# A graph-network layer on one Trainium2 core: four output banks filled with the bias by copies, edge rows in rings of eight, edge output moved ahead on TensorE

## The chip, the cores and the metric

The kernel runs on one core of one Trainium2 chip. The metric is the device time of one execution in microseconds (us), as a median over several runs. The core has TensorE (matrix multiply and transpose, results into PSUM banks), VectorE (DVE in the rows), ScalarE (ACT), GpSimd (POOL) and SyncE (SP). Each works through its own program in order and waits on semaphores for the others. In the rows, PE is TensorE's matrix part and PEld its loading of weights.

## The reference, cut to what matters

There are 100,000 nodes with 128 features and 25,000 edges with 64 features, all float32; `dst` is sorted.

```python
h = relu(layernorm(x))                                  # rows of 128
m_in = concat([h[src], edge_attr_64], axis=1)
messages = relu(m_in @ msg_w1 + msg_b1) @ msg_w2 + msg_b2
aggregated = segment_sum(messages, dst, num_segments=100000)
u = relu(concat([h, aggregated], axis=1) @ upd_w1 + upd_b1)
out = x + u @ upd_w2 + upd_b2
```

## The kernel before, in words

Nodes are taken in 49 groups of 2048 rows (`G`, `GN`): 128 partitions by 16 tiles (`T`) of 128 features. Each group also takes 512 edges (`GE`): four tiles of gathered source rows (`xs`) and four of gathered destination rows (`xd`). Every engine has a function `group(i, k)` that is called for g = 0 to 48 and writes out its order by hand; no scheduler is involved.

A group's nodes go through in four quarters of 512. Normalised tiles `y` are transposed by TensorE into bank `bT` (line 938), ScalarE applies relu into `hT` (L556), TensorE multiplies by `U1a` into `bP0` (`update`, L947), ScalarE applies bias and relu into `uT` (`evac_u`, L619), TensorE multiplies by `U2` into an output bank (`output`, L960), and VectorE adds the bank to the rows of `xin` (`add_out`, L852). Quarters 0 and 2 use bank `bO0`, quarters 1 and 3 use `bO1`. The last bias, `c2`, must be in a bank before the four products of `output` add to it. For quarter 0 a copy by VectorE puts it there (`seed`, L766), for quarter 1 a copy by ScalarE (L650), and for quarters 2 and 3 a small matmul (`bias`, L954).

The edges run beside this: gathered rows are normalised by ScalarE into `ys` and `yd` (L574), transposed, multiplied (lines 997 to 1016) and summed along the sorted destinations by a scan on VectorE (L876). ScalarE turns the scan into `ueT` (L667), and TensorE multiplies it into bank `bE` (`update_edges`). VectorE adds `bE` to `xd` (L903). SyncE stores these rows to a spare table (`keep_rows`), and GpSimd scatters them over the output rows.

The normalisation of group g + 1 is prepared within group g. VectorE takes statistics (L699) and a chain of small steps gives mean, `rstd` and `shift`; its middle step is a square root on ScalarE (L589), which stands behind quarter 2's `evac_u`. `ys` needs `shift`, and on ScalarE quarter 3's `evac_u` stands behind the four `ys` tiles:

```python
norm_edges(1 - s, (k + 1) % R, range(0, C))   # L671: four ys tiles, after shift
evac_u(g, 3)                                  # L672: uT3, for output(bO[1], uT[3])
norm_edges(1 - s, (k + 1) % R, range(C, NE))  # L674: two yd tiles
```

GpSimd gathers two groups ahead (`AHEAD`) into rings of four buffers (`R`): per group eight gathers (L501) and four scatters (L506).

Of the kernel before, what the change touches and what calls it, by code (L numbers as in the profile page):

```python
# [6 lines left out]
def bass_preln_gnn(  # L7
# [33 lines left out]
    ACT = mybir.ActivationFunctionType  # L41
# [16 lines left out]
    AHEAD = 2  # L58
    assert 2 * DE == P and C == 4 and T == 16 and 8 < TV < 12
    assert G == -(-EDGES // GE) and LAST % R == 0  # L60
# [10 lines left out]
    LN = 12  # L71
# [8 lines left out]
    with ctx:  # L80
# [41 lines left out]
        xs = [sb(f"xs{s}", [P, C, D]) for s in range(R)]  # L122
        xd = [sb(f"xd{s}", [P, C, D]) for s in range(R)]
# [11 lines left out]
        st_sum, st_dif = sb("st_sum", [P, NT]), sb("st_dif", [P, NT])  # L135
# [41 lines left out]
        s_src = [sem(f"s_src{s}") for s in range(R)]  # L177
        s_store = [sem(f"s_store{s}") for s in range(R)]
        s_keep = [sem(f"s_keep{s}") for s in range(R)]
        s_scat = [sem(f"s_scat{s}") for s in range(R)]  # L180
# [51 lines left out]
        def filled(i, k, slots):  # L232

            return (R // slots) * i + k // slots + 1

        def landed(g):

            return 2 * C * 16 * (g // R + 1) - (C * 16 if g % R == 0 else 0)
# [21 lines left out]
        def _(sp):  # L260
# [84 lines left out]
            def step(i, k):  # L345
                g = R * i + k
                static = isinstance(g, int)
                if not static or g > 0:
                    keep_rows(g - 1, (k - 1) % R)
                if not static or g + 3 <= LAST:  # L350
                    if not static or g > 0:
                        sp.wait_ge(s_store[(k - 1) % R], 16 * filled(i, k - 1, R))
                    load_x(NODE_LAST if static and g + 3 == LAST else (g + 3) * GN, (k + 3) % R)
                if not static or g + 2 <= LAST:
                    sp.wait_ge(p_ea, g + 1)
                    sp.wait_ge(v_run, g + 1)
                    load_mask(g + 2, k % 2)
                    load_attr(EDGE_LAST if static and g + 2 == LAST else (g + 2) * GE, k % 2)
                sp.wait_ge(v_out, Q * (g + 1))
                sp.dma_start(node_rows(out, g * GN), xin[k % R][:, :, :]).then_inc(s_store[k % R], 16)  # L360

            def last_step():

                k = LAST % R
                last_before = (LAST - 1) % R
                keep_rows(LAST - 1, last_before)
                sp.wait_ge(s_store[last_before], 16 * filled(0, LAST - 1, R))
                for q in range(Q):
                    sp.wait_ge(v_out, Q * LAST + q + 1)
                    sp.dma_start(node_rows(out, NODE_LAST)[:, 4 * q:4 * q + 4, :],  # L370
                                 xin[k][:, 4 * q:4 * q + 4, :]).then_inc(s_store[k], 16)

            for k in range(R):
                step(0, k)
            with sp.Fori(1, LAST // R - 1) as i:
                for k in range(R):
                    step(i, k)
            for k in range(R):
                step(LAST // R - 1, k)
            last_step()  # L380
            for k in range(R):
                sp.wait_ge(s_keep[k], 16 * (LAST // R))
                sp.wait_ge(s_store[k], 16 * (LAST // R + Q * (k == 0)))
# [3 lines left out]
        def _(pool):  # L387
# [111 lines left out]
            def gather(n, t, g):  # L499
                for c in range(C):  # L500
                    pool.indirect_dma_start(t[:, c, :], None, x,  # L501
                                            bass.IndirectOffsetOnAxis(in_idx[:, g, n, c:c + 1], 0)).then_inc(s_src[g % R], 16)

            def scatter(g, table):
                for c in range(C):
                    pool.indirect_dma_start(out, bass.IndirectOffsetOnAxis(table[:, g, c:c + 1], 0), xd[g % R][:, c, :], None,  # L506
                                            bounds_check=NODES - 1, oob_is_err=False).then_inc(s_scat[g % R], 16)

            pool.wait_ge(s_in_idx, 2)

            for g in range(G):
                n, old = g + AHEAD, g + AHEAD - R
                if n < G:
                    if old >= 0:
                        pool.wait_ge(s_ye, 2 * old + 1)
                    gather(0, xs[n % R], n)
                    if old >= 0:
                        pool.wait_ge(s_scat[n % R], 16 * C * (old // R + 1))
                        pool.wait_ge(s_keep[n % R], 16 * (old // R + 1))
                    gather(1, xd[n % R], n)  # L520
# [8 lines left out]
            for k in range(R):  # L529
                pool.wait_ge(s_scat[k], 16 * C * (LAST // R))  # L530

            with pool.If(late != 0):
                pool.wait_ge(s_store[LAST % R], 16 * (LAST // R + Q))
                for k in range(R):
                    pool.wait_ge(s_keep[k], 16 * (LAST // R))
# [14 lines left out]
            pool.wait_ge(s_scat[LAST % R], 16 * C * (LAST // R + 1))  # L550
# [3 lines left out]
        def _(act):  # L554
# [15 lines left out]
            def norm_edges(s, r, js):  # L570

                for j in js:
                    t, tile, k = (xs[r], ys, j) if j < C else (xd[r], yd, j - C)
# [13 lines left out]
            def root(chain, j=slice(0, NT)):  # L587
                act.wait_ge(s_ln, LN * chain + 6)
                nc.scalar.activation(st_root[:, j], st_v[:, j], ACT.Sqrt).then_inc(s_root, 1)  # L589
# [21 lines left out]
            norm_edges(0, 0, range(C))  # L611
# [10 lines left out]
            def group(i, k):  # L622
# [13 lines left out]
                if g == 0:  # L636
                    act.wait_ge(s_ln, 2 * LN)
                    norm_edges(0, 0, range(C, NE))
                norm_edges(s, k % R, range(NE, 2 * C))
# [29 lines left out]
                if more:  # L669
                    act.wait_ge(s_ln, LN * (g + 3))  # L670
                    norm_edges(1 - s, (k + 1) % R, range(0, C))  # L671
                evac_u(g, 3)  # L672
                if more:
                    norm_edges(1 - s, (k + 1) % R, range(C, NE))  # L674
# [9 lines left out]
        def _(dve):  # L684
# [10 lines left out]
            def stats(r, js):  # L695

                for j in js:
                    t, k = (xin[r], j) if j < T else (xs[r], j - T) if j < T + C else (xd[r], j - T - C)
# [18 lines left out]
            def ln_variance(chain, s, j=slice(0, NT)):  # L717
# [11 lines left out]
                dve.wait_ge(s_ln, n + 4)  # L729
# [8 lines left out]
            def ln_newton1(chain, j=slice(0, NT)):  # L738
                dve.wait_ge(s_ln, LN * chain + 7)
# [3 lines left out]
            def ln_newton2(chain, j=slice(0, NT)):  # L743
                dve.wait_ge(s_ln, LN * chain + 8)
                V_.tensor_tensor(out=st_q[:, j], in0=st_dd[:, j], in1=st_v[:, j], op=ALU.mult).then_inc(s_ln, 1)

            def ln_rstd(chain, s, j=slice(0, NT), steps=1):
                dve.wait_ge(s_ln, LN * chain + 9)
# [3 lines left out]
            def ln_starts(chain, s, g):  # L752
                dve.wait_ge(s_ln, LN * chain + 10)
# [4 lines left out]
            def ln_shift(chain, s, j=slice(0, NT)):  # L758
                dve.wait_ge(s_ln, LN * chain + 11)
# [94 lines left out]
            def group(i, k):  # L854
                g, s = R * i + k, k % 2
                more = not isinstance(g, int) or g < LAST
                if more:
# [3 lines left out]
                    stats(nxt, range(T)).then_inc(s_tiles_stats, 1)  # L861
                    dve.wait_ge(s_src[nxt], landed(g + 1))
                    stats(nxt, range(T, NT)).then_inc(s_tiles_stats, 1)
# [4 lines left out]
                if more:  # L868
                    ln_variance(g + 2, 1 - s)

# [14 lines left out]
                if more:  # L885
# [16 lines left out]
                o = xd[k % R][:, :, :]  # L902
# [11 lines left out]
        def _(pe):  # L914
# [61 lines left out]
            def group(i, k):  # L976
# [31 lines left out]
                wait(pe, v_seed, g)  # L1008
# [18 lines left out]
                wait(pe, a_seed, g)  # L1027
# [54 lines left out]
```

## Time and profile before

| | |
|---|---|
| median of 3 runs | 795.09 us (794.38 to 796.0) |
| the profiled execution | 794.61 us, span 792.8 us |
| TensorE busy | 760.4 us (96%) |
| VectorE busy | 679.9 us (86%) |
| ScalarE busy | 662.5 us (84%) |
| GpSimd busy | 572.1 us (72%) |
| DMA | 166.00 MB, mean 209 GB/s |

The profile is of one execution. The span runs from its first to its last instruction. Busy time is a sum over stages; what a group waits for is seen in the timeline of one group, since groups 1 to 47 repeat each other. In a timeline row the columns are the start, the time, the engine, the line, the operation with the tile written and the tiles read, and how many instructions are merged; in brackets stands the idle time of the engine ahead of it and what ended it. Matmuls overlap, so the time that one takes of TensorE is the distance to the next start, not its own length.

### The profile page before, as it was taken

How to read it: one execution, taken by the hardware profiler on the slowest of the kernel's cores; microseconds unless marked ns; L12 is line 12 of the kernel's file. 1: busy time of each engine (PE TensorE's matmuls, PEld its weight loads, DVE VectorE, ACT ScalarE, POOL GpSimd, SP SyncE). 2: the span in 40 equal slices, each digit the busy share in tenths (PEclk: the TensorE clock that was granted, in tenths of full speed). 3: DMA queues.
4: the chain of work that ended last, by engine and by line, in shares of the span. 5: the costliest groups of instructions: out<-in, count | busy, mean ns of one | idle time of the engine just before them, and what ended most of it. 6: DMA issues, size and time to landing. Idle time of an engine off the chain costs nothing.

```text
span 792.8 us, 15433 instructions
## 1 busy us (share of the span) xinstructions
PE 760.4 (96%) x4340; PEld 551.9 (70%) x4340; DVE 679.9 (86%) x2585; ACT 662.5 (84%) x1483; POOL 572.1 (72%) x599
## 2 busy tenths in 40 slices
PE   2899999999999999999999999999999999999992
PEld 1577777677767777776777776777677677767771
DVE  6889899889889988988998998898899889889951
ACT  4778888888988888898888888898888888988880
POOL 6767777777777777777777777777777777777432
PEclk9999999999999999999999999999999999999997
DMA  6547666665666676666566666657666665765521
GB/s 188 191 165 243 221 188 227 228 212 193 238 232 194 236 235 206 205 231 232 193 246 236 198 220 235 225 191 246 235 197 232 235 216 198 238 237 194 180 102 55
DMA packets 75262, 166.00 MB, mean 209 GB/s; under 512 B 39405, under 2 KB 46853, under 8 KB 62765
## 3 DMA queue, kind: packets, MB, share of 16 engines
q1 hardware_dynamic: 54924, 128.53, 46.4%
q0 software_dynamic: 18816, 36.12, 14.6%
q8 instruction: 35, 0.57, 0.3%
q10 hardware_dynamic: 1440, 0.40, 0.3%
q14 instruction: 47, 0.38, 0.2%
HBM read 90.59 MB, written 76.86 MB: 211 GB/s over the span
## 4 chain that ended last, share of the span: by engine, by line
PE 94%; DVE 2%; ACT 1%; DMA 1%; issue 1%; POOL 0%; ACTq 0%; POOLq 0%; DVEq 0%
PE bO L960 22%; PE bP L947 22%; PE bT L938 17%; PE bE L960 5%; PE bP L997 5%; PE bM L1016 5%; PE bP L1000 5%; PE bM L1014 5%; PE bO L954 3%; PE bM L938 1%; PE bE L954 1%; PE bM L1012 1%; DMA b<-in_L_gnn_msg_b_dram 1%; DVE st L699 1%; POOL out_dram L506 0%
## 5 line engine op out<-in xcount | busy, mean ns | idle before, releaser
L506 POOL DMA_INDIRECT out_dram<-xd,row_idx x192 | 191.4, 997 | 82.5 <-issue 58.8
L501 POOL DMA_INDIRECT xs<-in_x_dram,in_idx x188 | 182.5, 970 | 57.3 <-issue 57.0
L501 POOL DMA_INDIRECT xd<-in_x_dram,in_idx x188 | 177.6, 945 | 57.3 <-issue 52.4
L960 PEld LDWEIGHTS bO<-U,uT 128*128 128x128 f32 x1568 | 195.2, 192 | 31.1 <-issue 23.7
L960 PE MATMUL bO<-U,uT 128*128 128x128 f32 x1568 | 209.1, 276 | 0.0
L947 PE MATMUL bP<-hT,U1a 128*128 128x512 f32 x392 | 205.2, 605 | 2.6 <-ACT hT L556 2.6
L619 ACT ACTIVATE uT<-bP,c 128x512 f32<-128x512 f32 x196 | 133.8, 683 | 54.9 <-PE bP L947 54.9
L852 DVE TENSOR_TENSOR xin<-bO,xin 128x512 f32<-128x512 f32 x196 | 134.2, 685 | 33.6 <-PE bO L960 33.6
L561 ACT ACTIVATE y<-xin,shift,rstd 128x128 f32<-128x128 f32 x344 | 159.9, 494 | 0.0
L699 DVE BATCH_NORM_STATS2 st<-xin 128x6 f32<-128x128 f32 x784 | 155.9, 276 | 2.6 <-DMA xin<-in_x_dram 2.6
L769 DVE TENSOR_SCALAR y<-xin,mean,rstd 128x128 f32<-128x128 f32 x440 | 128.9, 360 | 5.1
L938 PE MATMUL bT<-ident,y 128*128 128x128 f32 x784 | 122.2, 279 | 4.4 <-DVE y L769 4.4
L556 ACT ACTIVATE hT<-bT 128x512 f32<-128x512 f32 x196 | 115.2, 588 | 2.2 <-PE bT L938 2.2
L574 ACT ACTIVATE ys<-xs,shift,rstd 128x128 f32<-128x128 f32 x196 | 80.8, 482 | 39.5 <-DVE shift L760 39.5
L938 PEld LDWEIGHTS bT<-ident,y 128*128 128x128 f32 x784 | 89.9, 142 | 34.2 <-issue 25.7
L947 PEld LDWEIGHTS bP<-hT,U1a 128*128 128x128 f32 x392 | 66.9, 190 | 63.3 <-issue 63.3
L574 ACT ACTIVATE yd<-xd,shift,rstd 128x128 f32<-128x128 f32 x196 | 85.5, 490 | 0.0
L876 DVE TENSOR_TENSOR_SCAN run<-mask,run,bM 128x512 f32<-128x512 bf16 x49 | 62.7, 1279 | 24.5 <-PE bM L1016 24.5
L960 PEld LDWEIGHTS bE<-U,ueT 128*128 128x128 f32 x392 | 51.5, 192 | 1.9
L960 PE MATMUL bE<-U,ueT 128*128 128x128 f32 x392 | 51.7, 275 | 0.0
L997 PE MATMUL bP<-eaT,W1b 128*128 128x256 f32 x196 | 50.4, 380 | 0.0
L1016 PE MATMUL bM<-hdT,U1a 128*128 128x512 f32 x98 | 50.0, 592 | 0.0
(109 smaller groups left out, 922.4 us busy)
## 6 DMA issues: line engine op xcount, KB each, us to landing
xin<-in_x_dram SPq DMA_DIRECT2D x49, 1024.0 KB
out_dram<-xin SPq DMA_DIRECT2D x48, 1024.0 KB, 4.3
erow_dram<-xd SPq DMA_DIRECT2D x48, 256.0 KB
ea<-in_edge_attr_dram SPq DMA_DIRECT2D x49, 128.0 KB
mask<-mask_dram SPq DMA_DIRECT2D x49, 128.0 KB, 3.2
out_dram<-xd,row_idx POOLq DMA_INDIRECT x192
xs<-in_x_dram,in_idx POOLq DMA_INDIRECT x188
xd<-in_x_dram,in_idx POOLq DMA_INDIRECT x188
```

What stands on the lines that cost most here:

```text
L501: pool.indirect_dma_start(t[:, c, :], None, x, bass.IndirectOffsetOnAxis(in_idx[:, g, n, c:c + 1], 0)).then_inc(s_src[g % R], 16)
L506: pool.indirect_dma_start(out, bass.IndirectOffsetOnAxis(table[:, g, c:c + 1], 0), xd[g % R][:, c, :], None, bounds_check=NODES - 1, oob_i ...
L556: return nc.scalar.activation(o, i, ACT.Relu, scale=SQD)
L561: last = nc.scalar.activation(y[s][:, j, :], xin[r][:, j, :], ACT.Identity, scale=rstd[s][:, j:j + 1], bias=shift[s][:, j:j + 1])
L574: last = nc.scalar.activation(tile[s][:, k, :], t[:, k, :], ACT.Identity, scale=rstd[s][:, T + j:T + j + 1], bias=shift[s][:, T + j:T + j ...
L619: nc.scalar.activation(uT[k][:, :, :].rearrange("d c p -> d (c p)"), bP[0][:, :], ACT.Relu, bias=c1[:, 0:1]).then_inc(a_u, 1)
L699: last = nc.vector.bn_stats(st[:, j, :], t[:, k, :])
L769: return V_.tensor_scalar(y[s][:, k, :], xin[r][:, k, :], mean[s][:, k:k + 1], rstd[s][:, k:k + 1], ALU.subtract, ALU.mult)
L852: V_.tensor_tensor(out=o, in0=bO[q % 2][:, :], in1=o, op=ALU.add).then_inc(v_out, 1)
L938: last = nc.tensor.transpose(bank[:, k * P:(k + 1) * P], t, ident[:, :])
L947: mm(bP[0][:, :], U1a[:, :], h[:, :], start=True, stop=True).then_inc(p_pre, 1)
L960: last = mm(bank[:, c * D:(c + 1) * D], u[:, c, :], U2[:, :], start=False, stop=c == 3, skip_group_check=seeded)
```

## The change

Quarters 2 and 3 get their bias by copies too: VectorE fills `bO0` a second time in each group (`seed(g, 2)`, between the variance steps and the scan), and ScalarE fills `bO1` a second time, directly behind `evac_u(g, 3)`. The two bias matmuls of a group go (group 0 keeps its first two). VectorE adds quarter 1's output ahead of the `y` tiles 2 and 3. TensorE computes the edge output ahead of the transposes of the next group's quarter 0. The chain of small normalisation steps loses one (the mean now comes from one step, and `st_sum` goes). The gathered rows lie in rings of eight (`RE`) and GpSimd gathers four groups ahead (`EDGE_AHEAD`).

```diff
+    RE, EDGE_AHEAD = 8, 4
...
-    LN = 12
+    LN = 11
...
-        xs = [sb(f"xs{s}", [P, C, D]) for s in range(R)]
-        xd = [sb(f"xd{s}", [P, C, D]) for s in range(R)]
+        xs = [sb(f"xs{s}", [P, C, D]) for s in range(RE)]
+        xd = [sb(f"xd{s}", [P, C, D]) for s in range(RE)]
...
+            for n in range(AHEAD, EDGE_AHEAD):
+                gather(0, xs[n], n)
+                gather(1, xd[n], n)
             for g in range(G):
-                n, old = g + AHEAD, g + AHEAD - R
+                n, old = g + EDGE_AHEAD, g + EDGE_AHEAD - RE
...
                 evac_u(g, 3)
+                act.wait_ge(v_out, Q * g + 2)
+                nc.scalar.activation(quad_of(bO[1]), c2_quad, ACT.Copy).then_inc(a_seed, 1)
                 if more:
-                    norm_edges(1 - s, (k + 1) % R, range(C, NE))
+                    norm_edges(g + 1, range(C, NE))
...
-                V_.tensor_tensor(out=st_sum[:, j], in0=st[:, j, 1], in1=st[:, j, 4], op=ALU.add).then_inc(s_ln, 1)
...
+                V_.scalar_tensor_tensor(out=mean[s][:, j], in0=st_dif[:, j], scalar=0.5, in1=st[:, j, 4],
+                                        op0=ALU.mult, op1=ALU.add).then_inc(s_ln, 1)
...
-                V_.tensor_scalar(mean[s][:, j], st_sum[:, j], 0.5, None, ALU.mult).then_inc(s_ln, 1)
...
                 if more:
                     ln_variance(g + 2, 1 - s)
+                seed(g, 2)
...
-                    norm(g + 1, (k + 1) % R, 0, 2)
                 add_out(g, k % R, 1)
                 if more:
+                    norm(g + 1, (k + 1) % R, 0, 2)
...
-                    seed(g + 1, 0)
+                    seed(g, 4)
...
-                pe.wait_ge(v_out, Q * g + 1)
-                bias(bO[0], g)
+                pe.wait_ge(v_seed, 2 * g + 1)
                 pe.wait_ge(a_u, Q * g + 3)
                 update(g, 3, hT[1])
-                output(bO[0], uT[2], False).then_inc(p_out, 1)
-                if more:
-                    pe.wait_ge(s_y, (Q - 1) * g + 4)
-                    transposed(bT[0], quarter(1 - s, 0)).then_inc(p_hT, 1)
+                output(bO[0], uT[2]).then_inc(p_out, 1)
...
                 if more:
                     update_edges()
-                pe.wait_ge(v_out, Q * g + 2)
-                bias(bO[1], g)
+                    pe.wait_ge(s_y, (Q - 1) * g + 4)
+                    transposed(bT[0], quarter(1 - s, 0)).then_inc(p_hT, 1)
+                pe.wait_ge(a_seed, 2 * g + 1)
                 pe.wait_ge(a_u, Q * g + 4)
-                output(bO[1], uT[3], False).then_inc(p_out, 1)
+                output(bO[1], uT[3]).then_inc(p_out, 1)
```

On ScalarE, group 1 from quarter 2's `uT2` on, before (the number behind a name is that of the buffer):

```order
L619 ACTIVATE uT2<-bP0,c1 128x512
L589 ACTIVATE st_root<-st_v 128x24
L556 ACTIVATE hT1<-bT1 128x512
L667 ACTIVATE ueT<-run1,c1 128x512
L574 ACTIVATE ys0<-xs2,shift0,rstd0 128x128 x4
L619 ACTIVATE uT3<-bP0,c1 128x512
L574 ACTIVATE yd0<-xd2,shift0,rstd0 128x128 x2
L556 ACTIVATE hT0<-bT0 128x512
```

and the same stretch now:

```order
L625 ACTIVATE uT2<-bP0,c1 128x512
L595 ACTIVATE st_root<-st_v 128x24
L561 ACTIVATE hT1<-bT1 128x512
L673 ACTIVATE ueT<-run1,c1 128x512
L580 ACTIVATE ys0<-xs2,shift0,rstd0 128x128 x4
L625 ACTIVATE uT3<-bP0,c1 128x512
L680 ACTIVATE bO1<-c2 128x512
L580 ACTIVATE yd0<-xd2,shift0,rstd0 128x128 x2
```

The copy into `bO1` has come in between `uT3` and the `yd` tiles. On TensorE, the same group from quarter 1's output on, before:

```order
L960 MATMUL bO1<-U2,uT1 128x128 x4
L954 MATMUL bO0<-bias_parts,ones_b 128x512
L947 MATMUL bP0<-hT1,U1a 128x512
L960 MATMUL bO0<-U2,uT2 128x128 x4
L938 MATMUL bT0<-ident,y0 128x128 x4
L954 MATMUL bE<-bias_parts,ones_b 128x512
L960 MATMUL bE<-U2,ueT 128x128 x4
L954 MATMUL bO1<-bias_parts,ones_b 128x512
L960 MATMUL bO1<-U2,uT3 128x128 x4
```

and now:

```order
L969 MATMUL bO1<-U2,uT1 128x128 x4
L956 MATMUL bP0<-hT1,U1a 128x512
L969 MATMUL bO0<-U2,uT2 128x128 x4
L963 MATMUL bE<-bias_parts,ones_b 128x512
L969 MATMUL bE<-U2,ueT 128x128 x4
L947 MATMUL bT0<-ident,y0 128x128 x4
L969 MATMUL bO1<-U2,uT3 128x128 x4
```

The two bias matmuls on `bO0` and `bO1` are gone, and the transposes of the next group's `y0` have moved behind the edge output.

## Rows read from the trace of the kernel before

**Rows 1.** The page's first part: busy time, share of the span, instructions.

```profile
PE 760.4 (96%) x4340; PEld 551.9 (70%) x4340; DVE 679.9 (86%) x2585; ACT 662.5 (84%) x1483; POOL 572.1 (72%) x599
```

**Rows 2.** The chain that ended last, share of the span by engine.

```profile
PE 94%; DVE 2%; ACT 1%; DMA 1%; issue 1%; POOL 0%; ACTq 0%; POOLq 0%; DVEq 0%
```

**Rows 3.** TensorE's timeline of one group, columns as told above.

```profile
403.52 1.02 PE L947 MATMUL bP<-hT,U1a 128*128 128x512 f32 x2
...
405.71 0.38 PE L954 MATMUL bO<-bias_parts,ones_b 128*128 128x512 bf16 x1
406.01 1.10 PE L947 MATMUL bP<-hT,U1a 128*128 128x512 f32 x2
...
409.40 0.38 PE L954 MATMUL bO<-bias_parts,ones_b 128*128 128x512 bf16 x1
409.62 1.08 PE L960 MATMUL bO<-U,uT 128*128 128x128 f32 x8
...
418.84 1.02 PE L947 MATMUL bP<-hT,U1a 128*128 128x512 f32 x2
```

**Rows 4.** TensorE's weight loads in the same group.

```profile
409.30 0.10 PEld L954 LDWEIGHTS bO<-bias_parts,ones_b 128*128 128x128 bf16 x1
409.54 0.97 PEld L960 LDWEIGHTS bO<-U,uT 128*128 128x128 f32 x8
```

**Rows 5.** ScalarE's timeline of the same group.

```profile
404.58 0.69 ACT L619 ACTIVATE uT<-bP,c 128x512 f32<-128x512 f32 x1 [1.10 <-PE bP L947]
...
405.28 0.59 ACT L556 ACTIVATE hT<-bT 128x512 f32<-128x512 f32 x1
...
407.27 1.65 ACT L574 ACTIVATE ys<-xs,shift,rstd 128x128 f32<-128x128 f32 x4 [0.80 <-DVE shift L760]
408.83 0.67 ACT L619 ACTIVATE uT<-bP,c 128x512 f32<-128x512 f32 x1
409.40 0.87 ACT L574 ACTIVATE yd<-xd,shift,rstd 128x128 f32<-128x128 f32 x2
...
417.77 0.61 ACT L650 ACTIVATE bO<-c 128x512 f32<-128x512 f32 x1
418.30 0.50 ACT L561 ACTIVATE y<-xin,shift,rstd 128x128 f32<-128x128 f32 x1
```

**Rows 6.** VectorE's timeline of the same group.

```profile
405.41 0.30 DVE L736 RECIPROCAL st_r<-st_root 128x24 f32<-128x24 f32 x1 [0.41 <-ACT st_root L589]
...
407.06 0.17 DVE L760 SCALAR_TENSOR_TENSOR shift<-mean,rstd 128x24 f32<-128x24 f32 x1
407.16 0.60 DVE L769 TENSOR_SCALAR y<-xin,mean,rstd 128x128 f32<-128x128 f32 x2
...
411.35 0.68 DVE L766 COPY bO<-c 128x512 f32<-128x512 f32 x1
...
417.20 0.69 DVE L852 TENSOR_TENSOR xin<-bO,xin 128x512 f32<-128x512 f32 x1 [0.53 <-PE bO L960]
...
418.36 0.18 DVE L730 SCALAR_TENSOR_TENSOR st_v<-st_dd,st_q 128x24 f32<-128x24 f32 x1
419.04 1.28 DVE L876 TENSOR_TENSOR_SCAN run<-mask,run,bM 128x512 f32<-128x512 bf16 x1 [0.50 <-PE bM L1016]
```

**Rows 7.** Who waited for whom: engine, line, releaser, us in total, times, longest.

```profile
ACT uT L619 <- PE bP L947: 54.9, 50, 1.7
ACT ys L574 <- DVE shift L760: 39.5, 48, 1.4
```

**Rows 8.** GpSimd's timeline: the first scatter of two successive groups.

```profile
403.24 1.02 POOL L506 DMA_INDIRECT out_dram<-xd,row_idx  x1 [0.30 <-issue]
...
418.54 1.02 POOL L506 DMA_INDIRECT out_dram<-xd,row_idx  x1 [0.30 <-issue]
```

**Rows 9.** Two stretches: busy us by engine, then granted TensorE clock, DMA share, GB/s.

```profile
36.90:40.30 3.40, 3.40 (x15) 2.83 (x14) 2.62 (x8) 2.76 (x7) 2.48 (x4) 0.50 0.42 103
...
400.00:415.32 15.32, 15.32 (x89) 11.13 (x88) 13.67 (x54) 13.38 (x31) 11.66 (x13) 1.00 0.63 220
```

More of the change, by code:

```diff
@@ L58, in bass_preln_gnn @@
     AHEAD = 2
+    RE, EDGE_AHEAD = 8, 4
     assert 2 * DE == P and C == 4 and T == 16 and 8 < TV < 12
-    assert G == -(-EDGES // GE) and LAST % R == 0
+    assert G == -(-EDGES // GE) and LAST % RE == 0 and RE % R == 0
     NODE_LAST = NODES - GN
@@ L176, in bass_preln_gnn @@
         s_mask = [sem(f"s_mask{s}") for s in range(2)]
-        s_src = [sem(f"s_src{s}") for s in range(R)]
+        s_src = [sem(f"s_src{s}") for s in range(RE)]
         s_store = [sem(f"s_store{s}") for s in range(R)]
-        s_keep = [sem(f"s_keep{s}") for s in range(R)]
-        s_scat = [sem(f"s_scat{s}") for s in range(R)]
+        s_keep = [sem(f"s_keep{s}") for s in range(RE)]
+        s_scat = [sem(f"s_scat{s}") for s in range(RE)]
         s_late, s_back = sem("s_late"), sem("s_back")
@@ L371, in last_step @@
                                  xin[k][:, 4 * q:4 * q + 4, :]).then_inc(s_store[k], 16)
-            for k in range(R):
[L374 to L382, printed above, removed]
+            for k in range(RE):
+                step(0, k)
+            with sp.Fori(1, LAST // RE - 1) as i:
+                for k in range(RE):
+                    step(i, k)
+            for k in range(RE):
+                step(LAST // RE - 1, k)
+            last_step()
+            for k in range(RE):
+                sp.wait_ge(s_keep[k], 16 * (LAST // RE))
+            for k in range(R):
                 sp.wait_ge(s_store[k], 16 * (LAST // R + Q * (k == 0)))
@@ L515, in _ @@
                         pool.wait_ge(s_ye, 2 * old + 1)
-                    gather(0, xs[n % R], n)
+                    gather(0, xs[n % RE], n)
                     if old >= 0:
-                        pool.wait_ge(s_scat[n % R], 16 * C * (old // R + 1))
-                        pool.wait_ge(s_keep[n % R], 16 * (old // R + 1))
-                    gather(1, xd[n % R], n)
+                        pool.wait_ge(s_scat[n % RE], 16 * C * (old // RE + 1))
+                        pool.wait_ge(s_keep[n % RE], 16 * (old // RE + 1))
+                    gather(1, xd[n % RE], n)
                 if g == 1:
@@ L528, in _ @@
                     scatter(g - 1, row_idx)
-            for k in range(R):
-                pool.wait_ge(s_scat[k], 16 * C * (LAST // R))
+            for k in range(RE):
+                pool.wait_ge(s_scat[k], 16 * C * (LAST // RE))
             with pool.If(late != 0):
                 pool.wait_ge(s_store[LAST % R], 16 * (LAST // R + Q))
-                for k in range(R):
-                    pool.wait_ge(s_keep[k], 16 * (LAST // R))
+                for k in range(RE):
+                    pool.wait_ge(s_keep[k], 16 * (LAST // RE))
                 with pool.Fori(0, LAST) as g:
@@ L587, in root @@
             def root(chain, j=slice(0, NT)):
-                act.wait_ge(s_ln, LN * chain + 6)
+                act.wait_ge(s_ln, LN * chain + 5)
                 nc.scalar.activation(st_root[:, j], st_v[:, j], ACT.Sqrt).then_inc(s_root, 1)
@@ L610, in _ @@
             act.wait_ge(s_ln, LN)
-            norm_edges(0, 0, range(C))
+            norm_edges(0, range(C))
             act.wait_ge(p_hT, 1)
@@ L637, in group @@
                     act.wait_ge(s_ln, 2 * LN)
-                    norm_edges(0, 0, range(C, NE))
-                norm_edges(s, k % R, range(NE, 2 * C))
+                    norm_edges(0, range(C, NE))
+                norm_edges(g, range(NE, 2 * C))
                 norm_tiles(s, k % R, range(T - 4, T - 3))
@@ L670, in group @@
                     act.wait_ge(s_ln, LN * (g + 3))
-                    norm_edges(1 - s, (k + 1) % R, range(0, C))
+                    norm_edges(g + 1, range(0, C))
                 evac_u(g, 3)
+                act.wait_ge(v_out, Q * g + 2)
+                nc.scalar.activation(quad_of(bO[1]), c2_quad, ACT.Copy).then_inc(a_seed, 1)
                 if more:
-                    norm_edges(1 - s, (k + 1) % R, range(C, NE))
+                    norm_edges(g + 1, range(C, NE))
                     act.wait_ge(p_hT, Q * g + 5)
@@ L738, in ln_newton1 @@
             def ln_newton1(chain, j=slice(0, NT)):
-                dve.wait_ge(s_ln, LN * chain + 7)
+                dve.wait_ge(s_ln, LN * chain + 6)
                 V_.scalar_tensor_tensor(out=st_dd[:, j], in0=st_r[:, j], scalar=-0.5, in1=st_r[:, j],
@@ L743, in ln_newton2 @@
             def ln_newton2(chain, j=slice(0, NT)):
-                dve.wait_ge(s_ln, LN * chain + 8)
+                dve.wait_ge(s_ln, LN * chain + 7)
                 V_.tensor_tensor(out=st_q[:, j], in0=st_dd[:, j], in1=st_v[:, j], op=ALU.mult).then_inc(s_ln, 1)
             def ln_rstd(chain, s, j=slice(0, NT), steps=1):
-                dve.wait_ge(s_ln, LN * chain + 9)
+                dve.wait_ge(s_ln, LN * chain + 8)
                 V_.scalar_tensor_tensor(out=rstd[s][:, j], in0=st_q[:, j], scalar=1.5, in1=st_r[:, j],
@@ L752, in ln_starts @@
             def ln_starts(chain, s, g):
-                dve.wait_ge(s_ln, LN * chain + 10)
+                dve.wait_ge(s_ln, LN * chain + 9)
                 o = rstd[s][:, T + C:NT]
@@ L758, in ln_shift @@
             def ln_shift(chain, s, j=slice(0, NT)):
-                dve.wait_ge(s_ln, LN * chain + 11)
+                dve.wait_ge(s_ln, LN * chain + 10)
                 V_.scalar_tensor_tensor(out=shift[s][:, j], in0=mean[s][:, j], scalar=-1.0, in1=rstd[s][:, j],
@@ L860, in group @@
                     dve.wait_ge(s_ln, LN * (g + 2))
-                    stats(nxt, range(T)).then_inc(s_tiles_stats, 1)
-                    dve.wait_ge(s_src[nxt], landed(g + 1))
-                    stats(nxt, range(T, NT)).then_inc(s_tiles_stats, 1)
+                    stats(g + 1, range(T)).then_inc(s_tiles_stats, 1)
+                    dve.wait_ge(s_src[(g + 1) % RE], landed(g + 1))
+                    stats(g + 1, range(T, NT)).then_inc(s_tiles_stats, 1)
                     wait(dve, s_ye, 2 * g)
@@ L1007, in group @@
                     bias(bO[1], g)
-                wait(pe, v_seed, g)
+                wait(pe, v_seed, 2 * g)
                 output(bO[0], uT[0], g > 0).then_inc(p_out, 1)
@@ L1026, in group @@
                 transposed(bT[1], quarter(s, 3)).then_inc(p_hT, 1)
-                wait(pe, a_seed, g)
+                wait(pe, a_seed, 2 * g)
                 output(bO[1], uT[1], g > 0).then_inc(p_out, 1)
-                pe.wait_ge(v_out, Q * g + 1)
-                bias(bO[0], g)
+                pe.wait_ge(v_seed, 2 * g + 1)
                 pe.wait_ge(a_u, Q * g + 3)
                 update(g, 3, hT[1])
-                output(bO[0], uT[2], False).then_inc(p_out, 1)
-                if more:
-                    pe.wait_ge(s_y, (Q - 1) * g + 4)
-                    transposed(bT[0], quarter(1 - s, 0)).then_inc(p_hT, 1)
+                output(bO[0], uT[2]).then_inc(p_out, 1)
                 def update_edges():
```

37 lines of the change are left out of this document (19 added, 18 removed).

## The prediction

> **What bounds the kernel now.** I read the busy shares first, then the chain that ended last, then the timeline of one group engine by engine, and the waits last. TensorE shows 96% busy [rows 1] and 94% of the chain [rows 2], and groups 1 to 47 repeat every 15.32 us: the update of quarter 2 starts at 403.52 and again at 418.84 [rows 3]. By these alone TensorE is the bound, and taking matmuls away would pay. The timelines say more. Follow one loop. The quarter 2 update starts at 403.52 [rows 3]. ScalarE has idled 1.10 us for it and starts `uT2` at 404.58 [rows 5], which it does in nearly every group (54.9 us in 50 waits [rows 7]). Behind `uT2` on ScalarE stands the square root, and VectorE's reciprocal, idle 0.41 for it, starts at 405.41; its small steps end in `shift` at 407.06 [rows 6]. ScalarE, idle 0.80 for `shift`, starts the four `ys` tiles at 407.27, and quarter 3's `uT3` at 408.83, to end at 408.83 + 0.67 = 409.50 [rows 5]; 48 groups have this wait too [rows 7]. TensorE loads the first weights of quarter 3's output at 409.54 and multiplies at 409.62 [rows 3, 4]. From there it works 9.20 us without a pause worth naming to the next quarter 2 update at 418.84. So 6.10 us run through ScalarE and VectorE, 9.22 through TensorE, and the loop is 15.32.
>
> TensorE is tied with this loop: it reaches the bias matmul of `bO1` at 409.40 and is through it at 409.62. But that bias's own weights were in by 409.30 + 0.10, and the next load came only at 409.54, 0.04 after `uT3` ended [rows 4, 5]. TensorE is waiting for `uT3` under the cover of the bias matmul.
>
> **The bias matmuls that go.** Each takes TensorE 0.22 us (409.40 to 409.62 [rows 3]; its 0.38 overlaps the next). That is 0.44 a group, and neither is on the loop. The one on `bO0` ends in a wait already: the update of quarter 3 needs `hT1`, which ScalarE ends at 405.28 + 0.59 = 405.87 [rows 5], and it starts at 406.01 with or without the bias at 405.71 [rows 3]. The one on `bO1` covers the wait for `uT3`. Gain: 0. If both were on the loop it would be 0.44 a group, which is the first rival.
>
> **ScalarE's new copy.** It stands behind `uT3` and ahead of quarter 3's output, which now waits for it. ScalarE's next instruction after `uT3` started at 409.40, so the copy starts there. Its own wait, for quarter 1's addition out of `bO1`, is met: that addition now takes the place at 407.16 [rows 6] and by the 0.69 of such an addition ends near 407.85. The copy lasts 0.61 (the one that exists, at 417.77 [rows 5]), so it ends at 410.01. From a ScalarE end to TensorE's matmul it took 0.12 (409.50 to 409.62) and 0.14 (405.87 to 406.01); with 0.13 the output starts at 410.14, 0.52 late. What is queued behind the copy on ScalarE (`yd`, `hT0`, `y`, and so on) moves by the copy's distance to the next start, 418.30 - 417.77 = 0.53 [rows 5], thus in step with TensorE, whose row of products from there to the next quarter 2 update is unchanged. The loop becomes 15.84. Bounds for this term: 0.39 if the output starts at the copy's end, and 0.70 if the copy starts only at `uT3`'s end, 409.50, and lasts 0.68 like VectorE's [rows 6], with 0.14 behind it. I take 0.52, since the operation itself is in the rows.
>
> **VectorE's new copy.** It comes between the variance steps and the scan. A copy is 0.68 [rows 6]; the last variance step starts at 418.36 and the scan, idle 0.50 for TensorE, at 419.04. One small step less lets it start between 418.36 and 418.54, so the scan slips by 0 to 0.18. The scan would end by 419.22 + 1.28 = 420.50, and the reciprocal behind it waits for ScalarE until 405.41 + 15.32 = 420.73. So it costs 0. TensorE asks for this bank at about 421.3 and finds it full. If this cover were gone, the scan would slip by all of 0.68, 0.27 beyond the 0.41 that the reciprocal idles, and the loop by 0.27.
>
> The Trainium skill (Perfetto Trace Analysis, Identifying the Most-Contended Engine) judges VectorE by occupancy and TensorE by its weight-load share, and has the busiest engine be the one that matters. By that rule VectorE with 86% stands ahead of the loads with 70%, the copy's 0.68 would count in full, and 48 of them would bring 33 us. The idle 0.41, 0.53 and 0.50 that VectorE has in this group [rows 6] speak against it.
>
> **Orders and rings.** Quarter 1's addition moves up, ahead of `y` tiles 2 and 3, which come 0.6 to 0.7 later. They are done by 407.16 + 0.69 + 0.60 = 408.45 [rows 6]. TensorE now asks for them behind the edge output, with only four transposes left of its work up to 409.40, so after 408.45 by my estimate: 0. TensorE's edge output comes earlier and the transposes later, with the same sum, so it reaches quarter 3's output at 409.40 as before and waits 0.74 there. VectorE's last addition waits with it, and the 0.53 that VectorE idles at 417.20 moves there. GpSimd's 16 gathers of groups 2 and 3 and those of 4 and 5 now stand ahead of its first scatter, about 16 issues more than before. Only later gathers wait for a scatter, and with eight buffers for one four groups back. The number of transfers stays, as does SyncE's order. GpSimd issues 12 transfers in 15.30 (403.24 to 418.54) with no wait but its own 0.30 [rows 8], so at 15.84 it has room: 0.
>
> **Sum.** 47 repeating groups and the last one, where the same copy stands between `uT3` and the output, give 48 x 0.52 = 25.0 us. Group 0 I take at 0, between -0.44 and +0.52. The profiled execution of 794.61 (span 792.8) becomes 819.6. The median of the runs lies 0.48 above it, so I forecast **820.0**. With 0.39 and 0.70 the term is 18.7 and 33.6, and the case itself reaches from 813 to 829.
>
> **The rivals.** *One: TensorE alone is the bound.* The two matmuls would come off the path, 48 x 0.44 = 21 us, and the time would be 774. For it: 96% busy, 94% of the chain. Against it: the load at 409.54, right behind `uT3`. It decides if `uT3` could be ready 0.5 us and more sooner than here, so that the copy ended before TensorE came at 409.40. Chance 0.05.
>
> *Two: GpSimd sets the pace.* It never waits in rows 8, and its 15.30 is within 0.02 of the group's 15.32. If the others only follow it, the copies vanish in their slack, and the time stays near 794, or falls by 48 x 0.02 = 1. Against it: gathers run two groups ahead, and no engine in rows 7 waits for one. Chance 0.04. The Trainium skill (Perfetto Trace Analysis, What "DMA-bound" means) counts an issuing engine whose track is solid with transfers as such a bound; the trace has the solid track, yet no reader that waits for it.
>
> *Three: VectorE's copy is not covered.* At 0.27 more a group, 13 us more: 833, or some 853 if the whole 0.68 counted. It decides if the scan starts after 419.45. Chance 0.03.
>
> *Four: the clock.* TensorE ran 3.4 us at half clock (granted clock 0.50, the lower of 1.2 and 2.4 GHz) from 36.90 on, against 1.00 in the group from 400.00 on [rows 9]. TensorE now pauses in each group, 0.30 and 0.74. A stretch as long in every group would cost 48 x 1.7 = 82 us: 900. Against it: a 0.30 pause stands in each group now, at 1.00. Chance 0.02.
>
> **How the numbers follow.** The forecast has 0.86. With rivals three and four, slower by over 0.2% (about what a measurement of this kernel can tell from no change) has 0.91, within 0.2% 0.04, faster 0.05. The range of 8 in 10 needs nearly all of the likeliest case and no other: 812 to 829.
>
> **What would show it.** In the profile after, the groups repeat every 15.8 us. TensorE's load for quarter 3's output waits for ScalarE's copy, some 0.7 a group and over 30 us in all, and its busy share falls to about 93%. ScalarE still idles about 1.1 for quarter 2's product and 0.8 for `shift`. VectorE idles some 0.5 ahead of its last addition and almost nothing ahead of the scan. GpSimd shows waits. If the groups come in 14.9 us, the loop was read wrongly; if the clock row shows stretches at half speed, the fourth rival is right.

## The result and the profile after

The changed kernel takes 823.99 us (median of 4 runs, 822.93 to 824.51), the one before, run beside it, 794.74 (4 runs, 792.86 to 796.0): a ratio of 1.0369, 95% interval 1.0352 to 1.0385. The forecast was 820.0, the range 812 to 829. The profiled execution's span went from 792.8 to 821.1, by 28.3 us.

The page of the changed kernel, its busy line and the chain's shares, beside [rows 1] and [rows 2]:

```profile
PE 751.8 (92%) x4193; PEld 547.0 (67%) x4242; DVE 708.8 (86%) x2584; ACT 687.2 (84%) x1532; POOL 571.4 (70%) x599
...
PE 61%; ACT 21%; DVE 12%; issue 3%; ACTq 1%; POOL 0%; DMA 0%; DVEq 0%; POOLq 0%
```

TensorE works 8.6 us less than before, and the kernel takes 28 us longer. In the chain that ended last TensorE's share is now 61%, and ScalarE and VectorE hold 33% of it: the loop over three engines that [rows 2] hid under 94% TensorE now stands in the open. The waits say where it closes (us in total, times, longest):

```profile
POOL out_dram L508 <- DMA out_dram<-xin: 61.2, 15, 11.1
ACT uT L625 <- PE bP L956: 56.8, 50, 1.7
DVE xin L860 <- PE bO L969: 53.1, 98, 5.1
ACT ys L580 <- DVE shift L768: 40.0, 48, 1.4
PEld bO L969 <- ACT bO L680: 35.8, 48, 0.9
PE bO L969 <- ACT bO L680: 24.4, 48, 0.6
```

The two ScalarE rows of [rows 7] are nearly unchanged. New are the last two: in 48 groups TensorE waits for `bO` of line 680, which is the added copy.

**One group.** TensorE's timeline from quarter 2's update to the next one (start, us, instruction, and in brackets the idle time ahead and what ended it), against [rows 3]:

```profile
447.41 1.02 PE L956 MATMUL bP<-hT,U1a 128*128 128x512 f32 x2
...
452.83 0.60 PE L947 MATMUL bT<-ident,y 128*128 128x128 f32 x4
453.92 1.16 PE L969 MATMUL bO<-U,uT 128*128 128x128 f32 x8 [0.49 <-ACT bO L680]
454.91 0.60 PE L947 MATMUL bT<-ident,y 128*128 128x128 f32 x4
...
463.24 1.02 PE L956 MATMUL bP<-hT,U1a 128*128 128x512 f32 x2
```

Its weight loads around quarter 3's output, against [rows 4]; first the load that followed there, in the kernel before, then the two of the changed kernel:

```profile
410.43 0.47 PEld L938 LDWEIGHTS bT<-ident,y 128*128 128x128 f32 x4
```

```profile
453.92 0.97 PEld L969 LDWEIGHTS bO<-U,uT 128*128 128x128 f32 x8 [0.73 <-ACT bO L680]
...
454.80 0.47 PEld L947 LDWEIGHTS bT<-ident,y 128*128 128x128 f32 x4
```

ScalarE in the same group, against [rows 5]:

```profile
448.46 0.69 ACT L625 ACTIVATE uT<-bP,c 128x512 f32<-128x512 f32 x1 [1.13 <-PE bP L956]
...
451.16 1.65 ACT L580 ACTIVATE ys<-xs,shift,rstd 128x128 f32<-128x128 f32 x4 [0.80 <-DVE shift L768]
452.71 0.67 ACT L625 ACTIVATE uT<-bP,c 128x512 f32<-128x512 f32 x1
453.29 0.58 ACT L680 ACTIVATE bO<-c 128x512 f32<-128x512 f32 x1
453.80 0.87 ACT L580 ACTIVATE yd<-xd,shift,rstd 128x128 f32<-128x128 f32 x2
```

The loop can be walked as before: update at 447.41, `uT2`, `shift`, `ys`, `uT3`, then the copy, which ends at 453.29 + 0.58 = 453.87, and the load of the output's weights at 453.92. That is 6.51 us where it was 409.54 - 403.52 = 6.02. From this load TensorE takes 463.24 - 453.92 = 9.32 where it took 418.84 - 409.54 = 9.30. The group is 15.83.

VectorE, against [rows 6]:

```profile
446.88 0.18 DVE L738 SCALAR_TENSOR_TENSOR st_v<-st_dd,st_q 128x24 f32<-128x24 f32 x1
446.98 0.69 DVE L774 COPY bO<-c 128x512 f32<-128x512 f32 x1
447.61 1.28 DVE L885 TENSOR_TENSOR_SCAN run<-mask,run,bM 128x512 f32<-128x512 bf16 x1
449.30 0.30 DVE L744 RECIPROCAL st_r<-st_root 128x24 f32<-128x24 f32 x1 [0.41 <-ACT st_root L595]
...
455.12 0.69 DVE L860 TENSOR_TENSOR xin<-bO,xin 128x512 f32<-128x512 f32 x1 [0.40 <-PE bO L969]
...
461.61 0.69 DVE L860 TENSOR_TENSOR xin<-bO,xin 128x512 f32<-128x512 f32 x1 [0.56 <-PE bO L969]
```

Its copy fills the 0.50 ahead of the scan, and the reciprocal still waits 0.41 for ScalarE, as in [rows 6].

**Where the 28.3 us lie.** The scan runs once a group, so its starts cut the span. These are the scan's rows by line, of the kernel before and of the changed one (minimum, median, maximum in ns, first and last start in us):

```profile
L876 DVE TENSOR_TENSOR_SCAN run<-mask,run,bM x49: 1272/1279/1281, 33.4 to 771.4; 128x512 f32<-128x512 bf16 x49
```

```profile
L885 DVE TENSOR_TENSOR_SCAN run<-mask,run,bM x49: 1268/1280/1281, 34.0 to 796.4; 128x512 f32<-128x512 bf16 x49
```

With the second scans at 50.91 and 51.24:

| stretch | before | after | difference |
|---|---|---|---|
| to the second scan (start and group 0) | 50.91 | 51.24 | +0.33 |
| 47 groups, second scan to last | 720.51 | 745.13 | +24.62 |
| mean group | 15.330 | 15.854 | +0.524 |
| from the last scan to the end | 21.41 | 24.77 | +3.36 |

Of the last 3.36 us, 2.94 stand in one instruction: the drain that closes GpSimd's program. By the trace's records it lasts 5.949 us in the kernel before and 8.889 in the changed one. The other 0.4 is the copy of the last group: in the first kernel below, which has the long drain and not that copy, it is 24.34 from the last scan to the end.

### The profile page after: what moved, and what is told of

It is laid out like the page before. It is cut to its first block, busy times and chain, and to the rows that moved or that the text cites. A ratio compares the mean times of both kernels' runs of the same rounds, so it can differ in the third digit from the quotient of the medians.

```text
span 821.1 us, 15153 instructions
## 1 busy us (share of the span) xinstructions
PE 751.8 (92%) x4193; PEld 547.0 (67%) x4242; DVE 708.8 (86%) x2584; ACT 687.2 (84%) x1532; POOL 571.4 (70%) x599
## 4 chain that ended last, share of the span: by engine, by line
PE 61%; ACT 21%; DVE 12%; issue 3%; ACTq 1%; POOL 0%; DMA 0%; DVEq 0%; POOLq 0%
PE bP L956 15%; PE bO L969 12%; PE bT L947 11%; ACT ys L580 9%; ACT uT L625 7%; PE bM L1023 6%; PE bP L1006 5%; PE bP L1009 5%; PE bM L1025 5%; ACT bO L680 3%; DVE y L777 3%; DVE st_r L744 2%; PE bM L947 1%; DVE st_q L753 1%; DVE rstd L757 1%
## 5 line engine op out<-in xcount | busy, mean ns | idle before, releaser
L969 PE MATMUL bO<-U,uT 128*128 128x128 f32 x1568 | 212.7, 279 | 24.4 <-ACT bO L680 24.4
L969 PEld LDWEIGHTS bO<-U,uT 128*128 128x128 f32 x1568 | 195.0, 192 | 59.4 <-ACT bO L680 35.8
L947 PE MATMUL bT<-ident,y 128*128 128x128 f32 x784 | 120.4, 277 | 4.5 <-DVE y L777 4.5
L947 PEld LDWEIGHTS bT<-ident,y 128*128 128x128 f32 x784 | 92.1, 142 | 35.5 <-issue 25.7
L774 DVE COPY bO<-c 128x512 f32<-128x512 f32 x97 | 66.4, 685 | 0.0
L1023 PE MATMUL bM<-zT,V 128*128 128x512 f32 x98 | 50.0, 592 | 2.6
```

Source lines behind the costliest of these rows:

```text
L947: last = nc.tensor.transpose(bank[:, k * P:(k + 1) * P], t, ident[:, :])
L969: last = mm(bank[:, c * D:(c + 1) * D], u[:, c, :], U2[:, :], start=False, stop=c == 3, skip_group_check=seeded)
```

## The experiments

Groups are told as the mean from the second scan to the last, read from one profiled execution of each kernel. Times are compared with the kernel before on the same chip. Of its 20 runs beside the fifth to eighth kernels the slowest and the fastest are 3.27 us apart, which is 0.07 a group, so a difference of a few hundredths between two groups is not shown by one execution each.

**Does ScalarE's copy set the loop, or VectorE's, or something else?** Four kernels, each made from the changed one. In the first, quarter 3's bias is a matmul again and ScalarE's copy is gone:

```diff
-                act.wait_ge(v_out, Q * g + 2)
-                nc.scalar.activation(quad_of(bO[1]), c2_quad, ACT.Copy).then_inc(a_seed, 1)
...
-                pe.wait_ge(a_seed, 2 * g + 1)
+                pe.wait_ge(v_out, Q * g + 2)
+                bias(bO[1], g)
...
-                output(bO[1], uT[3]).then_inc(p_out, 1)
+                output(bO[1], uT[3], False).then_inc(p_out, 1)
```

> The changed kernel with quarter 3's bias put into bO1 by the matmul again; VectorE's copy, the orders and the rings of eight stay. Theory (ScalarE's copy lies on the loop, 0.52 us a group): groups come in 15.32 again, 48 x 0.52 = 25 us less than the changed kernel's 824, about 799. Rival (VectorE's copy is the cost): stays above 815. Rival (TensorE alone is the bound): one bias matmul more than the changed kernel, so slower than 824 by 48 x 0.22 = 11.

Measured: 798.07 us, ratio 1.0042 (1.0024 to 1.0059); groups 15.359. Nearly all of the loss is back; of what remains, 2.94 us are the drain, which this kernel has too. In the waits TensorE stands again behind `uT3`, not behind a copy:

```profile
PEld bO L967 <- ACT uT L625: 10.6, 47, 0.4
```

In the second, quarter 2's bias is a matmul again and VectorE's second copy is gone:

```diff
-                seed(g, 2)
...
-                pe.wait_ge(v_seed, 2 * g + 1)
+                pe.wait_ge(v_out, Q * g + 1)
+                bias(bO[0], g)
```

> The changed kernel with quarter 2's bias put into bO0 by the matmul again and VectorE's second copy left out; ScalarE's copy stays. Theory: that matmul lies in a wait of 0.30 and the VectorE copy under other waits, so the time stays at 824, within 2, and the groups come in 15.84. Rival (VectorE's copy is the cost, 0.27 to 0.68 a group): falls by 13 to 33 us, to 791 to 811.

Measured: 822.5 us, ratio 1.0342 (1.0320 to 1.0365), an interval that overlaps the changed kernel's; groups 15.861 against its 15.854. Its waits, the second of which is 24.5 us in the kernel before:

```profile
PEld bO L968 <- ACT bO L680: 36.0, 48, 1.0
DVE run L884 <- PE bM L1024: 29.1, 48, 1.2
```

The second row is the idle time ahead of the scan, back in full: without the copy VectorE waits there. So in the groups neither the copy on `bO0` nor the matmul that it replaced is worth anything.

The third does ScalarE's copy twice:

```diff
                 nc.scalar.activation(quad_of(bO[1]), c2_quad, ACT.Copy).then_inc(a_seed, 1)
+                act.wait_ge(a_seed, 3 * g + 1)
+                nc.scalar.activation(quad_of(bO[1]), c2_quad, ACT.Copy).then_inc(a_seed, 1)
...
-                pe.wait_ge(a_seed, 2 * g + 1)
+                pe.wait_ge(a_seed, 3 * g + 2)
```

> The changed kernel with ScalarE's copy into bO1 made twice, the second waiting for the first. Theory: the loop gets 0.52 to 0.65 longer again (a copy and a semaphore between the two), 25 to 31 us, 849 to 855. Rival (the copy hides in ScalarE's idle 1.1 and 0.8 a group and something else costs the time): stays at 824, within 3.

Measured: 854.37 us, ratio 1.0748 (1.0726 to 1.0771); groups 16.503, 0.65 more than with one copy. ScalarE's timeline shows the two, and the wait of TensorE grows from 35.8 us to 67.2:

```profile
453.50 0.67 ACT L625 ACTIVATE uT<-bP,c 128x512 f32<-128x512 f32 x1
454.07 0.58 ACT L680 ACTIVATE bO<-c 128x512 f32<-128x512 f32 x1
454.68 0.60 ACT L682 ACTIVATE bO<-c 128x512 f32<-128x512 f32 x1
```

```profile
PEld bO L971 <- ACT bO L682: 67.2, 48, 1.5
```

The fourth keeps the copy but has VectorE do it, behind quarter 1's addition:

```diff
-                act.wait_ge(v_out, Q * g + 2)
-                nc.scalar.activation(quad_of(bO[1]), c2_quad, ACT.Copy).then_inc(a_seed, 1)
...
                 add_out(g, k % R, 1)
+                seed(g, 3)
...
-                pe.wait_ge(a_seed, 2 * g + 1)
+                pe.wait_ge(v_seed, 3 * g + 2)
```

> The changed kernel with the copy into bO1 for quarter 3 moved from ScalarE to VectorE, right behind quarter 1's addition. Theory: ScalarE's uT3 ends the loop again, groups of 15.32, about 799; VectorE idles 0.41, 0.56 and 0.49 in a group of the changed kernel, which takes in a copy of 0.6. Rival (VectorE is the bound): slower than 824, by up to 0.6 x 48 = 29 to 853. Rival (TensorE alone): 774 to 780, as no bias matmul of an output bank is left.

Measured: 798.47 us, ratio 1.0043 (1.0028 to 1.0058); groups 15.326. The same fill of the same bank costs nothing there. The timeline (VectorE, ScalarE, TensorE's loads) shows the copy done ahead of `uT3`:

```profile
408.81 0.69 DVE L772 COPY bO<-c 128x512 f32<-128x512 f32 x1
...
409.76 0.67 ACT L625 ACTIVATE uT<-bP,c 128x512 f32<-128x512 f32 x1
...
410.06 0.42 PEld L946 LDWEIGHTS bT<-ident,y 128*128 128x128 f32 x4 [0.22 <-DVE y L775]
...
410.55 0.97 PEld L968 LDWEIGHTS bO<-U,uT 128*128 128x128 f32 x8
```

```profile
PEld bT L946 <- DVE y L775: 14.8, 48, 4.6
```

But `uT3` no longer ends the loop alone, as was expected. It ends at 409.76 + 0.67 = 410.43, and the load of quarter 3's output follows only 0.12 later, where it was 0.04 in the kernel before. The transposes ahead of that load had waited 0.22 for `y` tiles of VectorE, and they do so in every group. These two waits are nearly tied here.

By these four the ScalarE copy's place in the loop is shown: taken away or moved off it, the groups fall by 0.50 to 0.53; doubled, they grow by 0.65.

**Can the loop be cut?** With no copy behind it, `uT3` can stand ahead of the four `ys` tiles, which the loop then no longer runs through. The edit, on the fourth kernel:

```diff
+                evac_u(g, 3)
                 if more:
                     act.wait_ge(s_ln, LN * (g + 3))
                     norm_edges(g + 1, range(0, C))
-                evac_u(g, 3)
```

> The fourth run's kernel (copy for quarter 3 on VectorE) with quarter 3's uT3 put ahead of the four ys tiles on ScalarE, where it idles for shift. Theory (uT3 behind ys ends the loop in the kernel before, tied with TensorE): uT3 is ready some 1.7 us earlier, TensorE reaches quarter 3's output without the bias matmul's 0.22 and goes on, groups of 15.10 to 15.20, 6 to 10 us below the fourth run's 798.5: 788 to 792. Rival (VectorE, which idles only 0.41 a group in the fourth run, holds the group): 15.32 stays, 798. Rival (TensorE alone): no change from the fourth run, as it does the same matmuls.

Measured, as the fifth kernel: 796.72 us, ratio 1.0028 (1.0017 to 1.0039); groups 15.304. This missed: at most 0.02 a group came of it. The wait for `y` tiles, there already in the fourth kernel, holds the group, and has grown. TensorE's loads (timeline, then the waits in total):

```profile
408.68 0.42 PEld L946 LDWEIGHTS bT<-ident,y 128*128 128x128 f32 x4 [0.29 <-DVE y L775]
```

```profile
PEld bT L946 <- DVE y L775: 18.2, 48, 4.6
```

The changed kernel has quarter 1's addition ahead of `y` tiles 2 and 3. With a copy behind that addition as well, TensorE's transposes wait for these tiles in every group. (In the ninth kernel below, with the tiles ahead of the addition again and without VectorE's copy for quarter 2, the wait falls to 4.8 us in 2 times; which of the two did it was not tried alone.)

The eighth kernel is the same edit alone on the kernel before:

> The kernel before with uT3 put ahead of the four ys tiles on ScalarE and nothing else. Theory (TensorE and uT3 are tied at quarter 3's output): uT3 is no longer late, but TensorE with its bias matmul comes no sooner than before, so the groups stay at 15.28 to 15.32 and the time within 2 us of 794.7. Rival (only ScalarE's chain bounds, TensorE has slack): groups some 0.2 shorter, 785.

Measured: 792.86 us, ratio 0.9966 (0.9954 to 0.9979); groups 15.309, 0.02 below. So the loop is tied in the kernel before, as the prediction read it: with `ys` out of it, the rest takes only 0.02 less. That this rest is TensorE's own work alone is argued and not shown.

**What do the rings and GpSimd cost?** Rings of four and a lead of two groups, on the fifth kernel (this makes the sixth) and on the changed one (the seventh):

```diff
-    RE, EDGE_AHEAD = 8, 4
+    RE, EDGE_AHEAD = 4, 2
```

> The kernel of e5 with rings of four and gathers two groups ahead, as in the kernel before. Theory (GpSimd's 12 transfers take 15.26 to 15.30 a group and hold whatever goes faster, unless the deeper rings let the gathers lag): groups of 15.28 or so, and the last GpSimd drain back from 8.9 to 5.9 us: about 794. Rival (GpSimd has room): 3 us below e5 by the drain alone, 785 to 789.

Measured: 793.77 us, ratio 0.9982 (0.9973 to 0.9991); groups 15.262 against 15.304. The time fits the theory that GpSimd holds the groups, but its reason does not: the medians are 2.95 us apart, and the closing drain alone is 2.94 shorter (5.949 for 8.889). In the profiled executions the 47 groups took 2.0 us less and the stretch to the second scan 1.3 us more.

> The changed kernel with rings of four and gathers two groups ahead, everything else as changed. Theory: the groups stay at 15.84, as GpSimd has room there; the last drain of GpSimd goes from 8.89 back to 5.95 us if it belongs to the eight-deep rings: 824 - 3 = 821. Rival (the drain's length has another cause): 824, within 1. Rival (the rings bring time in the groups): above 826.

Measured: 820.64 us, ratio 1.0326 (1.0311 to 1.0341); groups 15.849, as with eight. The span is 818.0, and 2.95 of the 3.1 us saved lie behind GpSimd's last transfer. Its rows with rings of eight (the changed kernel, end at 821.1) and of four (this one, end at 818.0):

```profile
809.58 0.98 POOL L508 DMA_INDIRECT out_dram<-xd,out_idx  x1 [0.30 <-issue]
```

```profile
809.44 0.98 POOL L508 DMA_INDIRECT out_dram<-xd,out_idx  x1 [0.30 <-issue]
```

From there to the end it is 11.5 us and 8.6. The rings bring nothing in the groups and cost some 3 us at the end.

**The version that the runs point to.** One of the two added copies stays, on VectorE, where it takes the place of the bias that stood on TensorE's row between the edge work and quarter 3; quarter 2's bias stays a matmul under its cover; `y` tiles 2 and 3 ahead of quarter 1's addition again; `uT3` ahead of `ys`. Against the changed kernel:

```diff
+                evac_u(g, 3)
                 if more:
                     act.wait_ge(s_ln, LN * (g + 3))
                     norm_edges(g + 1, range(0, C))
-                evac_u(g, 3)
-                act.wait_ge(v_out, Q * g + 2)
-                nc.scalar.activation(quad_of(bO[1]), c2_quad, ACT.Copy).then_inc(a_seed, 1)
...
-                seed(g, 2)
...
+                if more:
+                    norm(g + 1, (k + 1) % R, 0, 2)
                 add_out(g, k % R, 1)
-                if more:
-                    norm(g + 1, (k + 1) % R, 0, 2)
+                seed(g, 3)
+                if more:
...
-                pe.wait_ge(v_seed, 2 * g + 1)
+                pe.wait_ge(v_out, Q * g + 1)
+                bias(bO[0], g)
...
-                pe.wait_ge(a_seed, 2 * g + 1)
+                pe.wait_ge(v_seed, 2 * g + 1)
```

> From the changed kernel: quarter 2's bias by matmul again, quarter 3's copy on VectorE behind quarter 1's addition, y tiles 2 and 3 ahead of that addition again, uT3 ahead of the ys tiles; rings of eight. Theory (the matmul on bO0 lies in a wait of 0.30, the one on bO1 is worth 0.2 a group once uT3 is early; VectorE has room for one copy): groups of 15.10 to 15.15, so 47 x 0.2 = 9 us less than the kernel before, and 3 more for GpSimd's last drain: 787 to 790. Rival (VectorE or its y tiles hold the group, as in e5): 15.30, 796. Rival (GpSimd holds it at 15.26 even with deep rings): 794 to 795.

> The kernel of e9 with rings of four and gathers two groups ahead. Theory (GpSimd's 12 transfers hold the groups at 15.26 when the lead is two groups): 15.26, 792, slower than e9 by 2 to 5 in spite of the drain of 5.95 in place of 8.89. Rival (the other engines hold both at 15.30): 3 us below e9, by the drain alone.

Measured: 790.75 us with rings of eight, ratio 0.9960 (0.9946 to 0.9975), and 787.72 with rings of four, ratio 0.9922 (0.9907 to 0.9937); groups 15.188 and 15.184. The tenth is some 6 us faster than the kernel before (787.72 for 794.16), and the fastest of all. The ninth missed its expectation by little: the groups fell to 0.14 below the kernel before, not to 0.18 and more. The tenth's theory missed: GpSimd does not hold the groups at 15.26, as they are shorter than that. What came is its rival's 3 us below the ninth by the drain, at groups of 15.18 and not 15.30. The tenth kernel's busy line and one group of its TensorE timeline:

```profile
PE 752.7 (96%) x4291; PEld 545.8 (69%) x4291; DVE 704.3 (90%) x2584; ACT 658.1 (84%) x1483; POOL 572.7 (73%) x599
```

```profile
402.39 1.10 PE L955 MATMUL bP<-hT,U1a 128*128 128x512 f32 x2
...
405.32 0.60 PE L946 MATMUL bT<-ident,y 128*128 128x128 f32 x4
405.76 1.06 PE L968 MATMUL bO<-U,uT 128*128 128x128 f32 x8
406.65 0.60 PE L946 MATMUL bT<-ident,y 128*128 128x128 f32 x4
...
417.58 1.10 PE L955 MATMUL bP<-hT,U1a 128*128 128x512 f32 x2
```

From one quarter 3 update to the next it is 15.19 us, and between the transposes at 405.32 and the output at 405.76 no wait is left. GpSimd issues its 12 transfers a little more slowly than the groups run here, as 15.30 in [rows 8] against 15.18: its lead, from the end of a group's last gather to VectorE's statistics on those rows, shrinks from 18.6 us for group 3 to 6.7 for group 46. Over 49 groups it does not run out; that it would bind in a longer run is only argued.

## Why the prediction came out as it did

**What bounds the kernel: right.** The loop through `uT2`, `shift`, `ys` and `uT3`, tied with TensorE, is borne out by the first, third and fourth kernels and by the eighth. (Where the working has 9.20 us for TensorE's part, its own rows give the 9.22 that it sums with.) TensorE's 96% and its 94% of the chain [rows 1, 2] gave no hint of it. The Trainium skill (Perfetto Trace Analysis, Identifying the Most-Contended Engine) judges VectorE by occupancy and has the engine with the highest optimised first; the prediction took from this a full price for VectorE's copy, 33 us. The kernel without that copy has the same groups (15.861 against 15.854), so here the timeline decides and not occupancy.

**Bias matmuls that go, gain 0: right.** Putting back the one on `bO0` changed no group; putting back the one on `bO1` left the groups at 15.359, 0.03 from the fourth kernel's 15.326, which lacks it. It gains only once the wait that it covers is gone: in the last two kernels its removal is worth up to 0.12 a group (15.309 in the eighth kernel, 15.184 in the tenth, which differ in other places too).

**ScalarE's copy, +0.52 a group, 48 x 0.52 = 25.0: right, with two small misses.** Measured are 24.62 in 47 groups and 0.4 in the last. In the group shown the load of the output's weights came 6.51 - 6.02 = 0.49 late, as the copy took 0.58 and not 0.61; it followed the copy's end by 0.05, as it had followed `uT3`'s by 0.04. The products behind it, which I had called unchanged, took 9.32 for 9.30; why was not tried. That the two misses of 0.03 and 0.02 offset each other is luck. By the matmul rows the output would be only 6.51 - 6.10 = 0.41 late and the products 0.10 longer. But that split comes from where the row of the first product starts: together with its load at 453.92, and 0.08 behind its load in the kernel before (409.62 for 409.54). From that load to the load of the transposes it is 454.80 - 453.92 = 0.88 now and 410.43 - 409.54 = 0.89 before, so the eight products take no longer. The 0.13 that I put between ScalarE's end and the matmul holds such a distance between load and row.

**VectorE's copy, 0: right in the groups.** Of the idle times, the 0.50 ahead of the scan went as foreseen. The one ahead of quarter 0's addition did not move to quarter 3's, as I had it: 0.56 stays at 461.61, and a new 0.40 stands at 455.12. It costs nothing.

**The signs foreseen** came with it: groups of 15.8 us, the load's wait for the copy at 35.8 us in 48 times (0.75 each), ScalarE's idle 1.13 and 0.80, GpSimd's waits, TensorE's share at 92% where I had put 93%.

**Orders, 0: right here, and not harmless.** Together with the copy behind it, the same order is what the fifth kernel's gain was lost to.

**Rings and GpSimd, 0: the step that failed.** I counted transfers and waits in the groups, where it is indeed 0, and did not ask what the rings do at the end of the program. There GpSimd's closing drain takes 8.889 us for 5.949. These 2.94 us are most of the 3.3 by which the growth of the span (28.3) exceeds the sum (25.0). Group 0, taken at 0 between -0.44 and +0.52, came to +0.33: VectorE's copy stands ahead of the first scan with nothing to cover it (start 34.0 for 33.4, and 33.2 in the second kernel, which lacks the copy). The rest of the 4 us by which the forecast was low is the distance from the profiled execution to the median, 0.48 before and 823.99 - 822.93 = 1.06 after.

**The rivals.** TensorE alone as bound (774) and GpSimd as pace (794) fell with the time. GpSimd is busy as long as it was (571.4 us, for 572.1 before), but its waits for the stores have grown to 61.2 us from 30.7. By what the Trainium skill (Perfetto Trace Analysis, What "DMA-bound" means) says of a solid track it would be a bound, if a track with 0.30 between transfers is counted as solid. The tenth kernel's groups, shorter than GpSimd's own pace, show that here it was not. VectorE's copy uncovered (833) fell by the second kernel. The clock fell by the mean granted clock, 0.989 for 0.990 before, and by the row of the group shown, which holds a pause of 0.49 and stayed at 1.00 (busy us by engine, clock, DMA share, GB/s), against [rows 9]:

```profile
447.41:463.24 15.83, 15.15 (x86) 11.02 (x86) 14.25 (x53) 13.88 (x31) 11.94 (x13) 1.00 0.65 224
```

## What to carry to other kernels

When every group repeats, walk one period engine by engine until the walk closes on the instruction that it began with: an operation added to that loop costs its whole distance to the next start, whatever the engine's share, and the same operation on a busier engine can cost nothing if it lies beside the loop. A bias or a small product that seems to cost TensorE time may be standing in a wait that is there anyway; find out what is late next before removing it. Deeper rings need a reader that waits for them, and the end of the program is to be priced as well as its groups.

## What was not expected of the hardware

GpSimd's closing drain lasted 8.889 us in each of the seven kernels here with rings of eight, the changed one included, and 5.949 in each of the five with rings of four, the kernel before included, whatever else differed. The pairs that differ in the rings alone are 3.35 us (the changed kernel and the seventh), 2.95 (fifth and sixth) and 3.03 (ninth and tenth) apart in time. The rings bring twelve more semaphores, bigger buffers and a longer lead; which of these the drain pays for was not tried and stays open.

In the changed kernel ScalarE's two copies of 128x512 differ by their place: the added one, directly behind `uT3`, took 0.58 us by the median of 49, the old one, between two `y` tiles, 0.62 by the median of 48. Why was not tried. And where TensorE waits for an operand, the row of the first product can start together with its weight load (both at 453.92), where without a wait it starts about 0.1 us behind (454.91 for a load at 454.80). A late start is therefore better compared load with load than matmul with matmul.
